# Another order of VectorE's and ScalarE's work inside the units of a cross attention

**Profile.** How to read it: one execution, slowest core, us unless ns; L and a number is a source line. 1 busy time by engine, 2 the same in 40 slices (tenths; PEclk the granted TensorE clock), 3 DMA queues, 4 the chain that set the end, 5 groups by cost and what they waited for, 6 DMA issues and landing times.

```text
span 1289.5 us, 21901 instructions
## 1 busy us (share of the span) xinstructions
PE 1191.6 (92%) x7114; PEld 943.3 (73%) x7114; DVE 919.0 (71%) x1826; ACT 761.9 (59%) x1768; POOL 618.7 (48%) x612
## 2 busy tenths in 40 slices
PE   4899999999689999678899999999999999999996
PEld 3788888888534444356788888888888888888884
DVE  5678888877479998666766766676676666766762
ACT  3787777775378889654655545454554445545541
POOL 4224788887588775232333434433334344333331
PEclk9999999999899999888999999999999999999998
DMA  6465345433386764503010110010101100101000
GB/s 196 162 229 180 125 147 188 150 122 90 99 180 174 218 173 123 147 25 123 30 37 22 32 39 20 24 37 28 45 12 33 45 20 24 37 28 37 1 17 16
DMA packets 117991, 110.72 MB, mean 86 GB/s; under 512 B 67488, under 2 KB 82336, under 8 KB 117664
## 3 DMA queue, kind: packets, MB, share of 16 engines
q1 hardware_dynamic: 117920, 109.82, 28.9%
HBM read 71.00 MB, written 24.12 MB: 74 GB/s over the span
## 4 chain that ended last, share of the span: by engine, by line
PE 47%; DVE 11%; ACT 7%; issue 5%; SPq 2%; DMA 1%; POOL 1%; DVEq 0%; ACTq 0%
PE bank L2115 37%; PE bank L2160 3%; ACT pr L2030 2%; PE bank L2141 2%; ACT f_h L1429 2%; PE bank L1505 2%; PE bank L1494 1%; PE bank L1498 1%; DVE s_nmax L1772 1%; DVE f_h L1205 1%; SPq L1125 1%; DVE a_xln L1741 1%; DVE a_xo L1799 1%; DVE qT_lo L1765 1%; DVE f_hmax L1211 1%
## 5 line engine op out<-in xcount | busy, mean ns | idle before, releaser
L2030 ACT ACTIVATE pr<-bank,s_nbias,q_scale 128x256 f32<-128x256 f32 x256 | 141.2, 561 | 150.3 <-DVE s_nbias L1778 150.2
L1940 POOL TENSOR_TENSOR pr<-pr,p_rden 128x512 f32<-128x512 f32 x64 | 99.0, 1547 | 193.5 <-DVE p_rden L1782 193.5
L1929 POOL TENSOR_TENSOR q_sq<-q_raw 128x512 f32<-128x512 f32 x64 | 67.8, 1060 | 162.0 <-ACT q_raw L2018 162.0
L1790 DVE TENSOR_TENSOR pT_lo<-bank,pT_hi 128x512 fp32r<-128x512 f32 x128 | 82.5, 686 | 53.8 <-ACT pT_hi L2039 53.7
L440 DVE SCALAR_TENSOR_TENSOR D<-bank,D 128x384 f32<-128x384 f32 x128 | 70.2, 553 | 61.8 <-PE bank L963 53.5
L2115 PE MATMUL bank<-wo_hi,oT_hi 128*128 128x512 f32 x256 | 105.8, 413 | 8.8 <-DVE wo_lo L1726 6.8
L2115 PE MATMUL bank<-wq_hi,a_xT_hi 128*128 128x512 f32 x256 | 106.7, 417 | 5.7 <-DVE a_xT_lo L1745 5.7
L1936 POOL TENSOR_TENSOR q_scale<-q_me,neg_half 128x4 f32<-128x4 f32 x64 | 65.0, 1015 | 79.9 <-DVE q_me L1761 79.9
L2115 PE MATMUL bank<-wo_lo,oT_hi 128*128 128x512 f32 x256 | 102.6, 401 | 0.0
L2115 PE MATMUL bank<-pool_r,a_xT_hi 128*128 128x512 f32 x256 | 102.3, 400 | 0.0
L2115 PE MATMUL bank<-wq_hi,a_xT_lo 128*128 128x512 f32 x256 | 102.0, 398 | 0.0
(11 more groups left out here) (291 smaller groups left out, 3708.3 us busy)
## 6 DMA issues: line engine op xcount, KB each, us to landing
w_stage<-in_L_ffn_w SPq DMA_DIRECT2D x48, 512.0 KB, 4.0
w_int_scratch<-w_stage_int SPq DMA_DIRECT2D x24, 256.0 KB, 2.3
x_res<-in_x SPq DMA_DIRECT2D x8, 512.0 KB, 6.2
ctx_in<-in_ctx SPq DMA_DIRECT2D x8, 512.0 KB, 5.7
kT_scratch<-kT_out SPq DMA_DIRECT2D x8, 512.0 KB, 3.5
v_scratch<-v_out SPq DMA_DIRECT2D x8, 512.0 KB, 4.6
planes<-in_L_ffn_pweight SPq DMA_DIRECT2D x16, 256.0 KB, 3.2
planes<-in_L_ffn_nweight SPq DMA_DIRECT2D x16, 256.0 KB, 3.6
```

The source lines that it names most:

```text
L1790: dve.tensor_tensor(pT_lo[:, j, :], psP[j][:], pT_hi[:, j, :].bitcast(F32), ALU.subtract).then_inc(s["p_lo"], 1)
L1929: pool.tensor_tensor(q_sq[:], q_raw[:], q_raw[:], ALU.mult).then_inc(s["q_sq"], 1)
L1940: pool.tensor_tensor(pr[:, GH // 2:], pr[:, GH // 2:], rden[:, GH // 2:].unsqueeze(2).to_broadcast([P, GH // 2, S]), ALU.mult).then_inc(s[ ...
L2030: last = act.activation(pr[:, h, :], psS[h // 2][:, (h % 2) * S:(h % 2 + 1) * S], ACT.Exp, bias=nbias[:, h:h + 1], scale=q_scale[:, p, h:h ...
```

**Starting point.**

| what | value |
|---|---|
| time, median of 3 (lowest to highest) | 1290.65 us (1289.7 to 1293.12) |
| the profiled execution: its time, its span | 1291.26 us, 1289.5 us |
| busy over the span: TensorE, VectorE, ScalarE, GpSimd | 92%, 71%, 59%, 48% |
| the same from 800 to 900 us, inside the attention | 98%, 69%, 50%, 39% |
| granted TensorE clock, 560 to 640 us (the first units) and 800 to 900 us | 0.91, 1.00 |
| split of a quarter of the output weights on VectorE, four in all | 2.29 us each |
| copy of a quarter of the output weights on ScalarE, units 1 to 4 | 1.91 to 1.94 us each |

**Task.**

```python
x = x + jnp.tanh(g_xattn[1]) * _L1_xattn_ref(_layernorm(x, axis=-1), ctx_2048, ...)
x = x + jnp.tanh(g_ffn[1]) * _L1_ffn_ref(_layernorm(x, axis=-1), ...)

# _L1_xattn_ref: B = 8, S = 256, 16 query heads on 4 key/value heads of 128, as the kernel's inputs are
q = rms_norm((hidden_states @ Wq).reshape(B, S, N_HEADS, HEAD_DIM), q_norm_w)
k = rms_norm((encoder_hidden_states @ Wk).reshape(B, S_enc, N_KV_HEADS, HEAD_DIM), k_norm_w)
v = (encoder_hidden_states @ Wv).reshape(B, S_enc, N_KV_HEADS, HEAD_DIM)
scores = jnp.einsum('bqhd,bkhd->bhqk', q, k) * scale      # k, v repeated over the groups
probs = jax.nn.softmax(scores, axis=-1)
out = jnp.einsum('bhqk,bkhd->bqhd', probs, v)
return out.reshape(B, S, N_HEADS * HEAD_DIM) @ Wo
```

**Change tried.** Five things change places; no instruction is added or removed. On VectorE the residual, and in the first four units the low part of a quarter of the output weights, come before `normalise` instead of after it. The normalised x comes after the low parts of o, q and the keys instead of before them, and the low part of the values comes after that. On ScalarE the copy of a quarter of the output weights comes directly after the high part of the probabilities, before the exponentials, instead of at the unit's end.

```diff
-        def kv_low(b, g):
+        def k_low(b, g):
             dve.wait_ge(s["kv_hi"], 2 * NKV * b + 2 * g + 1)
             k_src, v_src = k_and_v(b, g)
             dve.tensor_tensor(k_lo[:, g, :], k_src, k_hi[:, g, :].bitcast(F32), ALU.subtract).then_inc(s["kv_lo"], 1)
+
+        def v_low(b, g):
+            k_src, v_src = k_and_v(b, g)
             dve.wait_ge(s["kv_hi"], 2 * NKV * b + 2 * g + 2)
             dve.tensor_tensor(v_lo[:, :, g, :], v_src, v_hi[:, :, g, :].bitcast(F32), ALU.subtract).then_inc(s["kv_lo"], 1)
@@ between(), VectorE
             if n3 and n3[1] % NKV == 0:
                 x_low(tile_of(*n3))
+            if first and k < NKV:
+                if k == 0:
+                    dve.wait_ge(f["plane_out"], 16)
+                    dve.wait_ge(f["bias_out"], 16)
+                w_low(NKV + k)
             if first:
                 for c in W_TURNS.get(k, ()):
                     last_low(c)
+            if m is not None and k % NKV == 0:
+                residual(m, p)
             if m is not None and k % NKV == 2:
                 y_low(m)
@@ unit(), VectorE
             between(b, k, last, first)
             if n1:
                 normalise(u + 1)
-            m4 = ahead(b, k, NKV, last)
-            if k % NKV == 0 and m4:
-                normalised(tile_of(*m4), m4[1] // NKV)
-            if not (first and k == 0) and k % NKV == 0:
-                residual(tile_of(b, k) - 1, 1 if k == 0 else 0)
             o_low(u)
             if n2:
                 q_low(u + 2)
                 if n2[1] < NKV:
-                    kv_low(*n2)
-            if first and k < NKV:
-                if k == 0:
-                    dve.wait_ge(f["plane_out"], 16)
-                    dve.wait_ge(f["bias_out"], 16)
-                w_low(NKV + k)
-            m5 = ahead(b, k, NKV + 1, last)
+                    k_low(*n2)
+            m4, m5 = ahead(b, k, NKV, last), ahead(b, k, NKV + 1, last)
+            if k % NKV == 0 and m4:
+                normalised(tile_of(*m4), m4[1] // NKV)
+            if n2 and n2[1] < NKV:
+                v_low(*n2)
             if k % NKV == NKV - 1 and m5:
                 norm(tile_of(*m5), m5[1] // NKV)
@@ unit(), ScalarE
             p_high(u)
             if n3 and n3[1] % NKV == 0:
                 x_high(tile_of(*n3))
+            if first and k < NKV:
+                if k == 0:
+                    act.wait_ge(f["stored"], 16 * NT)
+                w_high(NKV + k)
...
             if n3:
                 q_copy(u + 3)
-            if first and k < NKV:
-                if k == 0:
-                    act.wait_ge(f["stored"], 16 * NT)
-                w_high(NKV + k)
```

More of the change, by code:

```diff
@@ L1895, in vector_part @@
         dve.wait_ge(f["hT1"], 16 * NT // 2)
-        kv_low(0, 0)
+        k_low(0, 0)
+        v_low(0, 0)
         w_low(2)
@@ L1905, in vector_part @@
         q_low(1)
-        kv_low(0, 1)
+        k_low(0, 1)
+        v_low(0, 1)
         norm(1, 1)
```

**Effect.** The kernel now needs 2.3% less time.

The changed kernel takes 1261.55 us (median of four, 1259.64 to 1262.13) against 1290.61 us: a ratio of 0.9769, 95% interval 0.9752 to 0.9787, or 29.1 us less. The profiled execution took 1262.09 us with a span of 1260.4 us.

What follows compares the result with a forecast made beforehand. The prediction took TensorE as the bound in the attention stage, losing time only to waits on VectorE. It counted 9 us for keys and q and 9 for the weights: 1290.65 - 18 = about 1272.5 us, between 1266 and 1281.

Steps and rivals of the forecast that it cites:

- 9 for each: Attention stage: 9 us gained from the waits for keys and q, and 9 us from moving the weight splits.
- Those three groups: TensorE's attention-stage waits on VectorE: 8.6 us for the keys' low part, 4.4 for q's, 6.8 for the output weights' split.
- the residual fits into VectorE's idle time before the reciprocal: Each unit: VectorE idles some 2.5 us for the exponentials; the residual (0.74 us, every fourth unit) goes there.
- part of the gain from keys and q comes back as a wait for the next probabilities: Next unit: VectorE's total falls only by the residual, so TensorE waits for normalised probabilities; of 13.0 us, 9 count.
- the 4 that the prediction let come back: Wait for the next unit's normalised probabilities: the part of the 13.0 us for keys and q not counted in the 9.
- a wait costs what is listed: TensorE's waits for keys and q were counted at their listed 13.0 us, those for the weights at 6.8.
- the weights give 9 us: First four units: 6.8 us of waits and 3 us of slow matmuls go, less 1 us for an overhang, giving 9.
- the half-clock stretch: Behind two of the weight waits, about eight matmuls each take 0.63 us against 0.40 later: an estimated 3 us in all.
- the 1 us subtracted for the unit where the split overhangs: First four units: the weight splits fit VectorE's idle time except in one unit, overhanging an estimated 0.5 us; 1 us deducted.

**Why the prediction was too small.**

**Outcome.** The change took 29.1 us off (1290.61 to 1261.55 us, ratio 0.9769, interval 0.9752 to 0.9787), where 18 us had been forecast, in a range whose lower end was 1266. The main cause: TensorE's waits for VectorE's low parts of keys, q and output weights (19.8 us listed) disappeared whole, two more of 1.9 and 0.5 us with them, and they had cost more than their listed time (TensorE's idle time ahead of an instruction, as the profile has it). Counted as below, the waits for keys and q come to about 16.4 us (13.0 listed, and an estimated 3.4 for 14 waits at 0.24) and those for the weights, with the slow matmuls behind them, to 13.3, together about 29.7. The weights moved alone gave 14.4 us, the new order inside the units alone gave 16.0 us; the prediction had counted 9 for each.

**Right: where the time was.** The prediction took TensorE as the bound and its waits for the low parts of keys and q and for the split of the output weights as what could go. Those three groups, 19.8 us as listed, are absent from the changed kernel's waits. That the residual fits into VectorE's idle time before the reciprocal was right too: the reciprocal still waits 1.22 us for the exponentials behind a residual.

**Wrong: part of the gain from keys and q comes back as a wait for the next probabilities (13 us counted as 9).** The argument was that VectorE's own total falls only by the residual's 0.74 us, so that the next probabilities come late. It fell by more, as two instructions changed their price by moving. Normalised x and keys' low part before, in VectorE's timeline:

```profile
936.69 1.26 DVE L1741 TENSOR_SCALAR a_xln<-a_x,a_mv,a_rstd 128x512 f32<-128x512 f32 x1
939.73 0.84 DVE L1751 TENSOR_TENSOR k_lo<-k_next,k_hi 128x256 fp32r<-128x256 f32 x1
```

GpSimd at the same time, still before:

```profile
936.12 1.55 POOL L1940 TENSOR_TENSOR pr<-pr,p_rden 128x512 f32<-128x512 f32 x1 [3.06 <-DVE p_rden L1782]
939.25 1.04 POOL L1929 TENSOR_TENSOR q_sq<-q_raw 128x512 f32<-128x512 f32 x1 [1.58 <-ACT q_raw L2018]
```

Each of the two started while one of these was running. GpSimd after, where the normalised x runs from 917.85 to 918.39 and the keys' low part from 917.51 to 917.92, both in the gap:

```profile
915.75 1.54 POOL L1946 TENSOR_TENSOR pr<-pr,p_rden 128x512 f32<-128x512 f32 x1 [3.06 <-DVE p_rden L1785]
918.89 1.04 POOL L1935 TENSOR_TENSOR q_sq<-q_raw 128x512 f32<-128x512 f32 x1 [1.59 <-ACT q_raw L2024]
```

Over all 16 normalised tiles of the kernel before and of the changed kernel there is no exception: where a GpSimd instruction was already running as it started, the normalised x took 1.26 or 1.27 us (15 before, 1 after), where none was, 0.54 or 0.55 (1 before, 15 after). With only the normalised x moved and the residual left it took 0.54 or 0.55 in 15 tiles of 16, with only the residual moved 1.26 or 1.27 in 15 of 16. Each slowed instruction shown here ended 0.28 us after GpSimd's, the normalised x and the keys' low part alike. The Trainium skill (SBUF — State Buffer, section Who interferes with whom) says that VectorE and GpSimd share one pair of memory ports, and that a VectorE instruction in a mode that uses two ports, or with two inputs from this memory beside a GpSimd instruction that reads it, waits while GpSimd holds the pair. The same section of the Trainium skill names tensor_scalar, the operation of the normalised x, among those that can enter such a mode; the tensor_tensor of the keys' low part has two such inputs. The traces agree in the times, 1.26 against 0.54 us and 0.84 against 0.41; which mode the tensor_scalar ran in, no run here shows. They agree as well in what does not slow down: the low part of o, one of whose two inputs is in PSUM, took 0.68 us beside GpSimd's scaling (from 916.32 us in the changed kernel) and alone.

So VectorE became free 0.74 + 0.72 + 0.43 = 1.9 us sooner at a batch's start, not 0.74; from the reciprocal to the sum of q's squares it took 7.32 us before and 5.51 after, 1.8 less. That this is what kept the gain was tested: with two reductions of 0.68 and 0.41 us put in front of the normalised x of the changed kernel, each batch took 0.70 us longer, and a wait for GpSimd's half of the probabilities (VectorE and GpSimd normalise one half each), 0.3 us each, was back in six of six batches. Six times 0.70 is 4.2 us, about the 4 that the prediction let come back: its reasoning was sound for the prices it used, but these belonged to a place, not to the instruction.

**Wrong: a wait costs what is listed.** Per batch the waits for keys and q were listed with 1.4 + 0.4 = 1.8 us, yet a batch became 2.35 us shorter (87.22 to 84.87). TensorE at that wait before:

```profile
938.20 1.04 PE L2160 MATMUL bank<-ident,pr 128*128 128x128 f32 x8
940.62 0.39 PE L2115 MATMUL bank<-k_hi,qT_hi 128*128 128x256 f32 x1 [1.39 <-DVE k_lo L1751]
```

and after:

```profile
917.84 1.04 PE L2166 MATMUL bank<-ident,pr 128*128 128x128 f32 x8
918.63 0.36 PE L2121 MATMUL bank<-k_hi,qT_hi 128*128 128x256 f32 x1
```

From start to start it is 2.42 against 0.79 us: 1.63 us lost, 1.39 listed. Without a wait the next matmul starts 0.25 us before the end of the one ahead (917.84 + 1.04 = 918.88, start 918.63; the profile's ends of matmuls are modelled); the listed idle time begins only at that end. The Trainium skill (TensorE: Matmul & The Clock Gate, section Step-by-step: what each phase is for) says that the draining of one matmul overlaps the filling by the next when they follow directly; the trace agrees, as far as modelled ends can tell, by that 0.25 us. Two such waits a batch make some 0.5 us, which with 1.8 gives 2.3 of the 2.35 measured.

**Wrong: the weights give 9 us.** With the weights moved alone, the first eight units became 13.2 us shorter (94.92 to 81.68) and the loop not at all. The three waits of 6.8 us and the half-clock stretch were sized well: matmuls after the two waits of 2.5 and 2.6 us lost 1.6 and 1.4 us (eight took 3.49 us from start to start where 0.235 each makes 1.88; seven took 3.09 where they make 1.65), together 3.1 us against the estimated 3. Missing was a wait of 1.9 us for the last layer's weights, which stand behind the last split on ScalarE and VectorE; it was listed as `b_w_lo` and went with the others. One of 0.5 us was listed as issue ahead of the first output projection and went too. And the 1 us subtracted for the unit where the split overhangs was not paid: in the changed kernel the reciprocal there does stand directly behind the split, without idle time between them, but the transposes of the next probabilities start at 589.91 us without a wait. From start to start the five waits took 10.78 us, where the same pairs of matmuls take 0.53 without a wait: 10.25 us lost, 1.0 more than listed. With the slow matmuls that makes 13.3, against 13.2 measured.

**What stays open.** The normalised x alone gave 13.3 us and the residual alone 9.3; they add to more than the 16.0 of both. In the loop they overlap by little (1.51 + 1.14 us a batch against 2.35): each removes the same 0.4 us wait in every other tile and shortens or removes the same wait for keys, and each on its own lets a wait for the next probabilities come back. Another 1.2 us stand in both since in each of these kernels only one of the two waits of 2.5 us for the weights was followed by slow matmuls, where both were before; what decided that is open. So up to 1.5 us of what a new order alone gained in the first eight units is not shown to come from the order. Some of the excess lies in the last batch and the end of the program, and its cause is open. How many of the 0.70 us a batch that the two reductions cost are due to the later turned q rather than the probabilities was read in one unit only (0.19 and 0.46).

**What to carry to other kernels.**

A duration read from a trace belongs to the place as well as to the instruction: before an order is changed, see which GpSimd instruction runs beside each VectorE instruction that moves, and price it without that neighbour if its new place has none (here 1.26 against 0.54 us). Look as well at what moves up behind it: with the residual alone moved, the low part of the values came to lie beside GpSimd's square of q and took 1.26 us instead of 0.41. Price a wait of TensorE from start to start against a unit without it, not by the listed idle time, and follow each late result to everything that waits behind it. Work that nothing needs soon belongs into an engine's idle time, and short results on which the busiest engine waits belong ahead of the rest.

**What the runs showed of the hardware.**

- VectorE's float32 tensor_scalar from on-chip memory to on-chip memory (128x512) took 0.54 us alone and 1.26 us when GpSimd had begun a tensor_tensor before it (one that started 0.06 us before the end of GpSimd's, in the kernel with two reductions added, took 0.54); its tensor_tensor with two such inputs (128x256) took 0.41 or 0.42 us alone and 0.66 to 1.26 us behind one.
- The order of starts has a part in who pays: with two reductions put in front of the normalised x of the changed kernel, the normalised x started at 920.62 us, before GpSimd's square of q at 920.73, and kept its 0.54 us, while the square took 1.67 us instead of 1.04. It does not settle it alone: the low part of the values started while that square was recorded as running, and kept its 0.42 us. VectorE and GpSimd in that run:

```profile
920.62 0.54 DVE L1744 TENSOR_SCALAR a_xln<-a_x,a_mv,a_rstd 128x512 f32<-128x512 f32 x1
921.08 0.42 DVE L1759 TENSOR_TENSOR v_lo<-v_next,v_hi 128x256 fp32r<-128x256 f32 x1
```

```profile
920.73 1.67 POOL L1938 TENSOR_TENSOR q_sq<-q_raw 128x512 f32<-128x512 f32 x1 [1.58 <-ACT q_raw L2027]
```

- TensorE's clock stayed at its upper level through the loop of the kernel before (granted clock 1.00 from 640 to 1200 us) with its waits of 1.4 us. Behind its waits of 2.5 and 2.6 us for the weights the matmuls slowed to 0.63 us, at a granted clock of 0.50 from 596 to 598 us. The length of the wait did not settle that: with the residual alone moved, a wait of 2.51 us at the same place was followed by matmuls of 0.39 to 0.40 us and a granted clock of 1.00 from 595 to 600 us.

```profile
595.39 0.47 PE L2115 MATMUL bank<-wo_hi,oT_hi 128*128 128x512 f32 x1 [2.51 <-DVE wo_lo L1726]
595.71 0.40 PE L2115 MATMUL bank<-wo_lo,oT_hi 128*128 128x512 f32 x1
```
